# x1 normalised on GpSimd, x supplied features first, small inputs gathered on the host, 20 fillers in the opening

## What was changed

Five things are changed. x in transposed form, the bias table and the small inputs (gate weights already repeated, biases, the router's weights) come from the host as three arrays; TensorE's transposes of x, ScalarE's copies of them, and the building of the bias table and gate weights are taken out. GpSimd normalises x1 (4 operations a group, after the third subtraction of the next group), in two alternating sets of buffers, and its two other operations of a group are put after the fourth subtraction. ScalarE's high part of x moves from before to after the second head transpose's copy. The prefilling stores go out between the loads of x. The opening has 20 fillers in one row, where it had 6, the transposes of x, and 4.

```diff
 # sync
-        load_x(0)
-        sp.dma_start(cin[:, :], conv).then_inc(s["ld_conv"], 16)
...
+        def load_xT(g):
+            if g > 1:
+                sp.wait_ge(s["v_ps"], g - 1)
+                sp.wait_ge(s["xlo_ok"], g - 1)
+            sp.dma_start(xTp[g % 2][:, :], xT_in[:, g * W:(g + 1) * W]).then_inc(ld_xT[g % 2], 16)
+        load_xT(0)
+        load_xT(1)
+        sp.dma_start(bias[:, :, :], bias_in_rows).then_inc(s["ld_bias"], 16)
+        sp.dma_start(pack[:, :], pack_in).then_inc(s["ld_pack"], 16)
+        load_x(0)
         load_x(1)
         for g in range(2, NG):
+            load_xT(g)
             load_x(g)
+            if g < FILL_TILES // DUMP // 2 + 2:
+                fill(2 * g - 4)
+                fill(2 * g - 3)
 # gpsimd
-        with pool.Fori(1, NG // 2) as i:
-            for n in range(2):
-                x_lo(2 * i + n, n)
-                bias_in(2 * i + n)
+        def x1_norm(g):
+            pool.wait_ge(s["rstd_ok"], g + 1)
+            for k in range(GT):
+                pool.tensor_scalar(tok[:, g * GT + k, :], res_a[g % 2][:, k, :], mv_a[g % 2][:, k, 0:1],
+                                   rstd_a[g % 2][:, k:k + 1], ALU.subtract, ALU.mult).then_inc(s["x1_ok"], 1)
+        for g in range(NG - 1):
+            if g > 0:
+                pool.wait_ge(s["logit_ok"], GT * g + 3)
+                x1_norm(g - 1)
+            if g + 2 < NG:
+                pool.wait_ge(s["logit_ok"], GT * g + GT)
+                x_lo(g + 2, g % 2)
+                bias_in(g + 2)
...
+        pool.wait_ge(s["logit_ok"], NT - 1)
+        x1_norm(NG - 2)
         pool.wait_ge(s["s_ps"], NT)
...
         rows_of(0)
+        x1_norm(NG - 1)
 # scalar, group_a
             exps(g, 2)
-            if turn:
-                x_evac(g + 2, q)
-                x_hi(g + 2, q)
             pT_evac(g, 2)
             oT_evac(g, 1)
+            if not isinstance(loads, int) or loads > 0:
+                x_hi(g + 2, q, loads)
 # tensor
-            if g + 2 < NG:
-                x_turn(g + 2)
...
-        warm(6)
-        x_turn(0)
-        warm(4)
+        warm(20)
         for h in range(H):
             z_mm(0, h)
-            if h == 1:
-                pe.wait_ge(s["ld_gw"], 32)
...
-            if h == 3:
-                x_turn(1)
-            if h == 5:
...
-                mm(bank[2][:, :], flip[:, :], hankel.rearrange("p h s -> p (h s)"), start=True, stop=True).then_inc(s["prep_ps"], 1)
 # vector, group_a
-            if not first:
-                x1_out(g - 1)
-            residual(g, 0)
+            residual(g, 0, q, free=free)
-        with dve.Fori(1, NG - 1) as g:
-            group_a(g)
+        with dve.Fori(1, NG // 2 - 1) as i:
+            for n in range(2):
+                group_a(2 * i + n, n)
...
-        x1_out(NG - 1)
```

More of the change, by code:

```diff
@@ L46 @@
 LN_EPS = 1e-5
-N_CONST, N_TABLES, N_MASK = 16, 26, 17
+N_CONST, N_TABLES, N_MASK = 14, 24, 17
 class Steps:
@@ L73, in spread, with decoder_layer @@
     return ap.unsqueeze(len(shape) - 1).broadcast_to(shape)
-def decoder_layer(nc, x, ctx_in, w_qk, w_v, w_out, b_out, conv, w_ig, b_ig, w_fg, b_fg, ln_w,
-                  sh_up, sh_down, ro_up, ro_down, router_w, out):
+def decoder_layer(nc, x, xT_in, ctx_in, w_qk, w_v, w_out, bias_in_rows, pack_in,
+                  sh_up, sh_down, ro_up, ro_down, out):
     es = ExitStack()
@@ L92, in decoder_layer @@
     out_tok = out.rearrange("(t a) s d -> (a s) t d", a=2)
-    conv_pad = nc.dram_tensor("conv_pad", (H, P), F32, kind="Internal").ap()
     slots = nc.dram_tensor("slots", (E * REG + FILL_TILES * P, ROW), F32, kind="Internal").ap()
@@ L109, in decoder_layer @@
     eps = sb("eps", [P, 1])
-    bout = sb("bout", [P, D])
     wv = sb("wv", [P, D])
@@ L118, in decoder_layer @@
     xT_lo = [sb(f"xT_lo{n}", [P, W], F32R) for n in range(2)]
-    cpad = sb("cpad", [H, P])
-    cin = sb("cin", [H, 2 * MAXPOS + 1])
     bias = sb("bias", [P, H, S])
-    gw = sb("gw", [2 * NH, 3 * D])
-    gwT = sb("gwT", [P, 3, 2 * NH])
     HR = P // GT
[L125 to L131, removed]
+    pack = sb("pack", [P, 6 * HR + 3 * P + 1 + E])
+    wg = [pack[:, n * 2 * HR:(n + 1) * 2 * HR].rearrange("p (y r) -> p y r", y=2) for n in range(3)]
+    bf, lnw, bout = (pack[:, 6 * HR + n * P:6 * HR + (n + 1) * P] for n in range(3))
+    bi = pack[:, 6 * HR + 3 * P:6 * HR + 3 * P + 1]
+    rw = pack[:, 6 * HR + 3 * P + 1:6 * HR + 3 * P + 1 + E]
     xT = sb("xT", [P, W])
@@ L155, in decoder_layer @@
     x1T = sb("x1T", [P, W])
-    hankel = probT[0:S, :].rearrange("p (h s) -> p h s", h=H)
     xTp = [xT, x1T]
@@ L191, in decoder_layer @@
     lnf = sb("lnf", [P, NT])
+    res_a = [res, hlw[:, :, :].rearrange("p (k h) d -> p k (h d)", k=GT)]
+    mv_a = [mv, mvf[:, 0:GT, :]]
+    rstd_a = [rstd[:, :], lnf[:, 0:GT]]
     rstdf = sb("rstdf", [P, NT])
@@ L250, in decoder_layer @@
     y0e = tkr[:, :, :].rearrange("p t r -> p (t r)")[:, 0:EARLY * D].rearrange("p (t d) -> p t d", d=D)
-    names = """ld_tok ld_tok1 ld_wqk ld_conv ld_hank bias_ok qzero_ok ld_attn ld_small ld_gw ld_wup ld_wdn ld_sh cpad_ok
-    const_p const_v wq_ok read_ok prep_ps gw_ok vsteps xT_ps xT_ok xhi_ok xlo_ok
+    names = """ld_tok ld_tok1 ld_wqk ld_bias qzero_ok ld_attn ld_pack ld_wup ld_wdn ld_sh
+    const_p const_v wq_ok read_ok gw_ok vsteps xhi_ok xlo_ok
     wqlo_ok z_ps z_ok s_ps v_ps v_ok logit_ok exp_ok pT_ps pT_ok av_ps o_ok oT_ps oT_ok pr_ps
@@ L268, in decoder_layer @@
     al_ok = [sem(f"al_ok{k}") for k in range(GT)]
+    ld_xT = [sem(f"ld_xT{n}") for n in range(2)]
     def g4(t):
@@ L316, in load_x, with fill @@
             sp.dma_start(tok[:, r, :], x_tok[:, r, :]).then_inc(s["ld_tok1" if g == 1 else "ld_tok"], 16)
+        def load_xT(g):
[7 more added lines that the diff above has]
+        sp.dma_start(pack[:, :], pack_in).then_inc(s["ld_pack"], 16)
         load_x(0)
-        sp.dma_start(cin[:, :], conv).then_inc(s["ld_conv"], 16)
-        sp.wait_ge(s["cpad_ok"], 3)
-        sp.dma_start(conv_pad, cpad[:, :]).then_inc(s["stored"], 16)
         load_x(1)
[L322 to L335, removed]
+        def fill(n):
             rows = slice(E * REG + n * DUMP * P, E * REG + (n + 1) * DUMP * P)
@@ L338, in _ @@
                 sp.wait_ge(s["pr_ps"], 2 * n)
+            else:
+                sp.wait_ge(s["pre_ok"], 1)
             sp.dma_start(slots[rows, :].rearrange("(b p) r -> p b r", p=P), prefill[:, :, :]).then_inc(s["st_out"], 16)
+        for g in range(2, NG):
+            load_xT(g)
+            load_x(g)
+            if g < FILL_TILES // DUMP // 2 + 2:
+                fill(2 * g - 4)
+                fill(2 * g - 3)
         sp.dma_start(sup[:, :], sh_up[0]).then_inc(s["ld_sh"], 16)
@@ L415, in _ @@
         sp.wait_ge(scat[NR - 1], 16 * 2 * RT)
-        sp.wait_ge(s["stored"], 16 * (1 + E))
+        sp.wait_ge(s["stored"], 16 * E)
         pair_loop(PAIRS[1] // NP, MATES // NP)
@@ L449, in _ @@
             result_out(g)
-        sp.wait_ge(s["stored"], 16 * (1 + E + NG))
+        sp.wait_ge(s["stored"], 16 * (E + NG))
     @block.gpsimd
@@ L461, in x_lo @@
                 pool.wait_ge(s["z_ps"], H * (g - 1))
-            pool.wait_ge(s["xT_ok"], g + 1)
             pool.tensor_tensor(xT_lo[q][:, :], xTp[q][:, :], xT_hi[q][:, :], ALU.subtract).then_inc(s["xlo_ok"], 1)
@@ L466, in bias_in @@
             r = g4(g * GT) if not isinstance(g, int) else slice(g * GT, g * GT + GT)
-            pool.wait_ge(s["ld_attn"], 16 * 4)
-            pool.wait_ge(s["xT_ps"], g + 1)
+            pool.wait_ge(s["ld_pack"], 16)
+            if isinstance(g, int) and g < 2:
+                pool.wait_ge(s["ld_tok1" if g == 1 else "ld_tok"], 16)
+            else:
+                pool.wait_ge(s["ld_tok"], 16 * g)
             pool.tensor_tensor(tok[:, r, :], tok[:, r, :], bout[:, :].unsqueeze(1).broadcast_to([P, GT, D]), ALU.add)\
@@ L473, in _ @@
                               base=0, pattern=[[-1, P]], channel_multiplier=1))
-        st(pool.memset(flip[:, :], 0.0))
-        st(pool.affine_select(out=flip[:, :].rearrange("p (a s) -> p a s", a=2), in_=flip[:, :].rearrange("p (a s) -> p a s", a=2),
-                              compare_op=ALU.not_equal, fill=1.0, base=1 - S, pattern=[[0, 2], [1, S]], channel_multiplier=1))
         st(pool.memset(trib[:, :], 1.0))
@@ L526, in _ @@
                 mst(pool.tensor_scalar(al[q][r, k, :, :], al[q][r, k, :, :], a_add[r, 0:1], None, ALU.add))
-        pool.wait_ge(s["ld_small"], 16 * 4)
         mst(pool.tensor_scalar(onlymask[:, :], onlymask[:, :], -2.0 * BIG, None, ALU.mult))
@@ L532, in weighted @@
             pool.wait_ge(s["h_ok"], 2 * g + 2)
+            if g == 0:
+                pool.wait_ge(s["x1_ok"], NT)
             if g > 0:
@@ L672, in _, with x_hi @@
     def _(act):
-        def x_hi(g, q):
-            act.wait_ge(s["xT_ok"], g + 1)
+        def x_hi(g, q, loads):
+            act.wait_ge(ld_xT[q], 16 * loads)
             if not isinstance(g, int) or g >= 2:
@@ L678, in x_hi @@
```

(126 more changed lines are left out.)

## The program it belongs to

```python
# x, ctx: (64, 64, 128) = 4096 tokens of 128 features; 8 heads of q, k of 64; bias from conv by distance
def attn(x):                       # stage A
    q, k = split(x @ W_qk, 2); v = x @ W_v
    p = softmax(q @ k.T * 64**-0.5 + conv[:, clip(j - i, -10, 10) + 10])
    return (p @ v) @ W_out + b_out
def xattn(q, ctx):                 # stage B: 4 heads, gates from w_igate, w_fgate, b_igate, b_fgate
    D = exp(log_D - max(log_D)); C = (q @ k.T) / sqrt(32) * D
    h = C / max(abs(sum(C)), exp(-max(log_D))) @ v
    return layernorm_per_head(h) * (1 + ln_weight)
def ffn(x):                        # stage C: a shared expert and 2 of 8 routed experts
    gates, idx = top2(softmax(x @ router_w))
    return shared(x) + sum(gates * expert[idx](x)) + x
x = layernorm(x + attn(x))         # x1
x = layernorm(x + xattn(x, ctx))   # x2
x = layernorm(x + ffn(x))
```

## Baseline

| | us |
|---|---|
| time, median of 3 runs | 444.7 |
| span of the profiled execution | 470.2 |
| TensorE busy between 30 and 125 us of the span (stage A) | 93.38 of 95.00 |
| VectorE busy there | 81.30 |
| ScalarE busy there | 71.94 |
| GpSimd busy there | 21.83 |
| granted TensorE clock there, share of full speed | 1.00 |

### One profiled run, no edit

The page is one execution under the profiler, slowest core; times in us unless marked ns, Lnnn a source line. Parts: engine busy times, 40 slices in busy tenths (PEclk is TensorE's granted clock), DMA queues, the critical chain, the costliest instruction groups (busy, mean ns, idle before and its releaser), DMA issues.

```text
span 470.2 us, 14331 instructions
## 1 busy us (share of the span) xinstructions
PE 437.5 (93%) x5094; PEld 375.8 (80%) x5095; DVE 315.0 (67%) x999; ACT 295.0 (63%) x649; POOL 189.0 (40%) x220
## 2 busy tenths in 40 slices
PE   8999999999998999999989999989778999899994
PEld 7688888888877667766658999978767998799963
DVE  5678888888888789887864787455434434343974
ACT  5678777867675989877648853444344554136654
POOL 5622022016200122227575655456656555545430
PEclk9999999999999999979798999998999999989999
DMA  4352324900000052111121252112212222224536
GB/s 124 93 148 57 101 54 114 238 25 2 3 25 1 26 185 89 47 44 46 58 64 58 64 130 70 52 45 77 70 56 72 76 68 75 77 58 158 194 100 197
DMA packets 47774, 38.11 MB, mean 81 GB/s; under 512 B 5104, under 2 KB 40944, under 8 KB 47712
## 3 DMA queue, kind: packets, MB, share of 16 engines
q1 hardware_dynamic: 42672, 27.64, 21.5%
q0 software_dynamic: 4320, 8.92, 5.6%
q10 hardware_dynamic: 720, 0.72, 0.5%
HBM read 19.30 MB, written 16.34 MB: 76 GB/s over the span
## 4 chain that ended last, share of the span: by engine, by line
PE 66%; DVE 15%; ACT 6%; issue 6%; another core or an unknown queue 5%; DVEq 1%; DMA 1%; ACTq 0%
PE bank L1419 6%; PE bank L1506 6%; PE bank L1464 5%; PE bank L1474 5%; PE bank L1292 3%; PE bank L1314 3%; PE bank L1295 3%; DVE negmax L1650 2%; DVE prob L1647 2%; PE bank L1132 2%; PE bank L1079 2%; PE bank L1122 2%; PE bank L1081 2%; PE bank L1080 2%
## 5 line engine op out<-in xcount | busy, mean ns | idle before, releaser
L658 POOL DMA_INDIRECT routed<-rh,zbuf x71 | 71.7, 1010 | 66.1 <-DVE rh L2085 41.3
L2085 DVE TENSOR_SCALAR rh<-bank,zbuf 128x128 f32<-128x128 f32 x71 | 24.7, 348 | 55.9 <-remote 23.9
L1506 PE MATMUL bank<-wdn,prob 128*128 x384 | 50.9, 283 | 9.6 <-DVE rh L2085 7.7
L1506 PEld LDWEIGHTS bank<-wdn,prob 128*128 128x128 f32 x384 | 46.4, 194 | 12.7 <-issue 9.0
L996 ACT ACTIVATE prob<-bank 128x512 f32<-128x512 f32 x48 | 27.6, 597 | 33.1 <-PE bank L1495 15.9
L554 POOL DMA_INDIRECT slots<-zbuf,slot x32 | 31.4, 982 | 23.7 <-PE bank L1419 9.1
L554 POOL DMA_INDIRECT slots<-tkr,slot x32 | 31.5, 984 | 14.9 <-issue 7.2
L1493 PE MATMUL bank<-xT_hi,wq_hi 128*128 128x256 f32 x96 | 30.0, 313 | 1.5 <-issue 1.0
L981 ACT ACTIVATE prob<-bank 128x512 f32<-128x512 f32 x23 | 13.6, 597 | 27.1 <-PE bank L1464 26.4
L1419 PEld LDWEIGHTS bank<-sdn,qblk 128*128 128x128 f32 x256 | 29.7, 192 | 0.5
L1419 PE MATMUL bank<-sdn,qblk 128*128 128x128 f32 x256 | 29.9, 275 | 0.0
(11 more groups left out here) (348 smaller groups left out, 1202.9 us busy)
## 6 DMA issues: line engine op xcount, KB each, us to landing
slots<-x2T SPq DMA_DIRECT2D x8, 585.0 KB, 5.4
zbuf<-slots SPq DMA_DIRECT2D x24, 130.0 KB
tkr<-in_x SPq DMA_DIRECT2D x8, 256.0 KB, 2.9
cs<-in_ctx SPq DMA_DIRECT2D x8, 256.0 KB, 2.8
wup<-in_L_ffn_routed_up SPq DMA_DIRECT2D x1, 2048.0 KB, 9.4
zbuf<-tkr SPq DMA_DIRECT2D x8, 256.0 KB
out_x<-x2T SPq DMA_DIRECT2D x8, 256.0 KB
tkr<-routed SPq DMA_DIRECT2D x6, 256.0 KB
```

The lines of the kernel that those rows point to most:

```text
L658: pool.indirect_dma_start(routed, bass.IndirectOffsetOnAxis(ap=xr[n][:, :].bitcast(I32)[:, DEST:DEST + 1], axis=0), yr[n % 4][:, :], None) ...
L1506: m = mm(bank[6 + a][:, 0:D], hTp[:, q, c // 2, c % 2, a, :], wdn[:, bass.ds(e * (FC * D) + c * D, D)], start=(c == 0), stop=(c == FC - 1))
```

## A guess before measuring

Stage A was taken as bound by TensorE, with short stretches of VectorE. Gains of 2.6 + 1.2 + 0.8 + 0.8 = 5.4 us, about 4.7 kept through stages B and C, gave 440.0 us, range 436.5 to 444.0.

## Timing with the edit

New time over old: 0.9897, so faster.

The changed kernel takes 440.9 us (median of 4 runs, 439.5 to 441.8) beside 445.2 us of the kernel before: ratio 0.9897, 95% interval 0.9868 to 0.9925. A second measurement, further down, gave 0.9870 (0.9828 to 0.9913). The profiled execution's span is 438.4 us.

What follows compares the result with a forecast made beforehand.

Steps and rivals of the forecast that it cites:

- Transposes of x: Stage A, TensorE: four transposes a group leave the chain in groups 0 to 5, 0.44 us each group, about 2.6 us.
- Normalisations: Stage A, VectorE: four operations, 1.12 us a group, leave; mostly slack, but 1.2 us gained in the last group, 0.8 earlier.
- short stretches: Earlier groups of stage A: brief parts of the chain on VectorE, counted as 0.8 us of gain from the normalisations.
- GpSimd fits between the subtractions: Stage A groups: four GpSimd normalisations at 476 ns need 1.9 us, within about 3 us between two VectorE subtractions.
- GpSimd holding VectorE off: Subtractions or turn to stage B held, about 0.6 us a group; with slow fillers about 448 us; slower by over 0.5%: 0.07.
- Opening: Before the first scores: work removed among z products worth over 2 us, less z starting later behind fillers; net about 0.8 us.
- The fillers were to end at 8.4 to 9.3 us: Opening, TensorE: 40 passes from 1.59 us, quickening between 6 and 7.7 us, end later than z began before, 7.6 us.
- Stages B and C keep 4.7 of 5.4 us: After stage A: stages B and C, with their own waits and clock, keep about 4.7 us of the 5.4 us sum.

## Afterwards

### Why the prediction was right in the time, and in which step it was wrong

The forecast was 440.0 us, from a sum of 5.4 us of which 4.7 were to last. Measured were 440.9 and 439.8 us in two series; the kernel before took 445.2 and 445.0.

**The main cause.** Stage A was paced by TensorE and VectorE together, and the change takes work from both: stage B begins 5.26 us earlier (144.32 instead of 149.58 us). Counted from the first scores of group 0 that is 4.70 us. With the normalisation of x1 alone put back on VectorE this stretch was 3.3 us longer (time 442.9 us); with four transposes a group alone put back on TensorE it was 2.0 us longer (441.4 us). Together they are 5.3 us, 0.6 us more than the change gave; the first of them also delays other work (below), which would explain that. So no gain is left over for the rest of the change, such as the copies of x that ScalarE no longer makes (0.6 us a group), though no run put those back alone. The opening moved the first scores by 0.56 us in one pair of traces and 0.17 us in another.

The sum of 5.4 us came out near the 5.26 us partly by luck: the transposes and the opening gave less than was counted, the normalisations more.

**Transposes of x, 2.6 us expected: 2.0 us.** Right in kind. They stood in the chain at 0.44 us a group, but not all of that was a saving: without them TensorE's weight load waits 0.3 us a group for ScalarE's copy of a head transpose, and the two passes behind it take 0.31 to 0.37 us instead of 0.22. With the transposes back a group was 0.31 us longer.

**Normalisations, 2.0 us expected, of which 1.2 in the last group: up to 3.3 us, and most of it elsewhere.** This is the step that failed. The forecast said that in most groups the time was slack beside TensorE, counted 0.8 us for short stretches there, for which it had no row, and placed the rest in the last group. The chain that ended last before the change shows otherwise. It holds the normalisations in every group from the second on; in a middle one (start us, us, what) they are 0.85 us:

```profile
75.75 0.13 DVE tkr L1641
...
76.01 0.11 DVE tkr L1641
...
76.26 0.61 DVE tkr L1641 x2
```

Between 30 and 125 us that chain spends about 35 us on VectorE; after the change it is 12. A busy share of 98% on TensorE (93.38 of 95.00 us) hid that, as its modelled tails count as busy. With the normalisation back, groups 2 to 6 are 2.8 us longer together (a middle group lasts 16.2 us instead of 15.5) and the last 0.56 us, all before its last scores. The 1.12 us that the forecast had counted there, behind the last scores, gave nothing: from these to stage B both kernels take 9.6 us, since VectorE's 1.12 us turned into a wait of 1.12 us behind filler matmuls.

How much of the 3.3 us the normalisation would cost by itself stays open. In that run GpSimd's other operations waited for VectorE's late subtraction, and TensorE for them; these waits sum to 1.4 us, so an estimate from them is 1.9 to 3.3 us. The attempt to separate this, with GpSimd released early, ran into the contention told below.

**GpSimd fits between the subtractions: right, with nothing to spare.** Four normalisations were to take 1.9 us, by 476 ns an operation. They take 3.14 us, 797 ns each. The 476 ns were the mean of 4 calls in one stretch; all 10 calls of that line before have a median of 816 ns. The gap is 3.2 us, and in a middle group the last one ends at 75.78 us, when the subtraction has just started at 75.72.

**GpSimd holding VectorE off, named as the way to the other side: real, and it decides where GpSimd may work.** The forecast took it from a 128x128 operation of 1.85 us in the opening, beside a memset; the trace has GpSimd's bias add beside its first 0.76 us, and the memset behind that. A subtraction is not held by a memset: the one at 18.09 us of the changed kernel lies wholly beside one and took 0.69 us. It is held by the bias add. With the normalisation on VectorE and GpSimd's operations released early, the subtraction fell on the bias add and took 1.39 us instead of 0.69, and the kernel 447.5 us, 0.7% slower than before; the forecast of this danger was 448 us. In the changed kernel the order of release keeps them apart. The Trainium skill, "SBUF — State Buffer", section "Who interferes with whom", says that a VectorE instruction with two inputs in SBUF contends with a GpSimd instruction that reads SBUF. The trace agrees: the subtraction has two such inputs and took 0.69 us alone and 1.39 us beside GpSimd's bias add, which reads SBUF.

**Opening, 0.8 us expected: 0.56 and 0.17 us.** Both of its terms were mis-sized. The work taken out from among the z products was to be worth over 2 us: from the start of z to the first scores it went from 8.73 to 7.75 us in one pair of traces and from 8.74 to 7.46 us in the other, so 1.0 and 1.3 us. The later start of z took back 0.42 and 1.11 us (7.61 to 8.03 and 7.39 to 8.50 us). The fillers were to end at 8.4 to 9.3 us; in six traces with the same 20 fillers z began behind them at 7.86 to 9.01 us, so the opening moves by about a microsecond from trace to trace. In the first of the two traces of the changed kernel a load that the forecast did not count held z up as well: the output weights, 64 KB, took 3.4 us from issue to landing before and 6.5 us after, where x, the bias table and the gathered inputs are asked for in the same first microseconds (no run took those away), and ScalarE waited for them until 8.72 us. With a semaphore of its own for the weights that it needed, the first scores came 0.5 us earlier, of which about 0.3 us are that wait (439.5 us, too little for the interval).

**Stages B and C keep 4.7 of 5.4 us:** the time fell by 4.3 us in one series and 5.2 us in the other, the start of stage B by 5.3 and 4.9. That B and C give something back, as the 0.7 us taken off the sum supposed, was not shown.

### What to carry to other kernels

Before work on a second engine is called slack, compare the period of a group with and without it, or count that engine's pieces in the chain: two engines that hand over to each other every microsecond, as here, can both be on the path, whatever the busier one's share says. Work moved to GpSimd that reads SBUF belongs where VectorE runs no operation with two inputs in SBUF; a wait on that operation's semaphore is enough to put it there, but it also passes on VectorE's delays (442.9 us with that wait, 447.5 us without). Take an operation's price from all its calls, not from the mean of a short stretch.

### What the runs showed of the hardware

A subtraction held off by GpSimd's bias add ended about 0.55 us after it in every case looked at, whenever it had started (GpSimd 79.47 to 80.67 us and subtraction 79.82 to 81.21 with early release; 29.77 to 30.96 and 29.99 to 31.50 in the kernel before; with early release also at 46.31, 63.16, 96.72 and 113.18 us). Its own 0.69 us lay mostly behind GpSimd's end: it was held, not slowed in proportion. A memset of GpSimd, 17.02 to 20.59 us in the changed kernel, held neither of the two subtractions beside it (0.69 us each).

In the opening the filler passes of the changed kernel began every 0.21 us up to 5.6 us and every 0.11 us from 5.8 us on, while the column of the granted clock reads 1.00 in each of these stretches; that column did not show this change of pace. The change came at a different moment in each trace of the same 20 fillers, from 5.4 to 7.7 us, and with it moved the start of z.
